# Four-layer graph network: later issue of loads that the first layer does not need, earlier issue of the adjacency

## The chip, the cores and the metric

The kernel runs on one core of one Trainium2 chip. The metric is the device time of one execution in microseconds (us). The core has five engines that run in parallel, each through its own instructions in order: TensorE (PE, matrix products), VectorE (DVE), ScalarE (ACT), GpSimd (POOL) and SyncE (SP). Here every load, store and on-chip copy by DMA is issued by SP. An engine waits for another, or for a DMA, at a semaphore.

## The reference

`x` is 16 batches of 512 nodes with 256 features; `adj` is one 512 x 512 adjacency for all of them. Four layers follow, each with a residual and a layer norm:

```
x = layernorm(x + L0(x, adj))     # masked multi-head attention, 8 heads of 32
x = layernorm(x + L1(x, adj))     # deg * (x Wi.T + b) + adj @ (x Wj.T)
x = layernorm(x + L2(x, adj))     # graph attention: softmax over neighbours of leaky(e_src + e_dst)
x = layernorm(x + L3(x, adj))     # as L1, other weights
# in L0: q, k, v = h @ W.T + b;  scores = q k.T / sqrt(32), -inf where adj == 0
#        out = softmax(scores) v @ Wo.T + bo
```

## The kernel before

**Tiling.** A batch is worked on as four tiles of 128 nodes. Each fp32 operand of a product is split into two fp16 halves (`_h`, `_l`, or `w_hi`, `w_lo`), and a product is three matmuls. For the scores of head h, the fp16 halves of q and k are laid over 96 partitions in `qkp`. This is the pack: twelve DMAs from `qk16` to `qkp` for the four heads of one half c of the features, three for each head.

**Order.** Nothing is scheduled at run time. Tables (`WHEN`, `FIRST`, `LAST`) give each step of each engine a number, a batch takes 2048 numbers, and each engine goes through its numbers in turn, so that up to four batches overlap. For the first two batches `FIRST` holds own numbers. At one number the order in `step` decides.

**The start of the program.** SP first issues the nine weights, with the first `xt` (x transposed) and the bias column behind wq and wk, then the adjacency (`stage_adj`, which lies in the space of `zm`), its transpose (`stage_adjT`, in that of `eT`), w2 again as rows (`wg`), and five rows of 256 numbers, each spread over 128 partitions (`a_src`, `a_dst`, `bo`, `b1`, `b3`). Behind them stand the load of `xr` (x as rows) for batch 0, that of `xt` for batch 1, and then the packs.

**Who needs what.** ACT: `other_weights` (L658) turns seven of the nine weights into `w_hi` as one instruction and waits for all seven; it stands ahead of the three `qk_high` steps (L689). POOL: `split_qk` (L588) makes the low half of q and k from that. SP: `pack` (L507) of half 0 waits for both halves of q and k. DVE: the third `evict_qk` (L853) waits until POOL has released the q buffer that it rewrites; then come the mask from `stage_adj` (L791, `setup_before_attention`) and `w_lo` of the other weights (L799, two instructions). PE: the first `v` product waits for the first of these two, then the scores of units 0 and 1 for the three packs of head 0, then the second `v` product, then unit 2 (L1086 in the trace; L1117 is the helper that all side products share). A unit is one tile of one head: scores on PE, `row_max` on DVE (L845, writes `z`), `exp_scores` on ACT (L665), a transposition on PE (L1093), `evict_pt` on ACT (L676). After unit 8, DVE runs `setup_later(2)` (L805 to L807), which waits until `wg` and all five rows have landed (`row_loaded`, six times 16). After unit 19 it copies `stage_adjT` (L819).

Of the kernel before, what the change touches and what calls it, by code (L numbers as in the profile page):

```python
# [13 lines left out]
P = 128  # L14
# [44 lines left out]
}  # L59
FIRST = [  # L60
    {
        "sync": {"load_xt": [53], "pack": [3522, 3885], "load_xr": [631], "store": [9425], "turn_x1": [5928, 5990],
                 "turn_x2": [6426, 6475], "turn_e": [7409, 7634, 7729, 7787], "turn_x3": [8082, 8368]},
        "gpsimd": {"scale_xt": [28], "split_xt": [236], "split_qk": [1390, 1448, 1975, 2663], "shift_xr": [4621],
                   "split_x1": [5401], "add_bias1": [5455], "split_x2": [6622], "split_x3": [7902], "add_bias3":
                   [8166], "e_low": [6867, 7266, 7331, 7401], "rsqrt": [5218, 5930, 7864, 9407]},
# [181 lines left out]
def build(nc, x, xT, adj, adjT, wts, w_gat, a_src, a_dst, b_col_in, b_out, b_layer, out):  # L248
    B, N, D = x.shape
# [14 lines left out]
    with ExitStack() as ctx:  # L264
# [3 lines left out]
        def sem(name):  # L268
            return ctx.enter_context(nc.semaphore(name))
# [85 lines left out]
        setup_act = sem("setup_act")  # L355
        setup_dve = sem("setup_dve")
        w_ready, b_ready, bo_ready = sem("w_ready"), sem("b_ready"), sem("bo_ready")
        qk_w_loaded, w_loaded, adj_loaded, row_loaded, b_qkv_loaded = (
            sem("qk_w_loaded"), sem("w_loaded"), sem("adj_loaded"), sem("row_loaded"), sem("b_qkv_loaded"))
        empty_step, power0_ready = sem("empty_step"), sem("power0_ready")  # L360
        b_col_ready, mask_ready = sem("b_col_ready"), sem("mask_ready")
        xt_loaded, xr_loaded, stored = sem("xt_loaded"), sem("xr_loaded"), sem("stored")
# [106 lines left out]
        @block.sync  # L469
        def _(sp):  # L470
            order = {n: i for i, n in enumerate(names)}
            for n in ("q", "k", "v", "o", "1i", "1j", "2", "3i", "3j"):
                sp.dma_start(stage_w[:, order[n]],
                             wts[order[n]].rearrange("(c p) o -> p c o", p=P)).then_inc(qk_w_loaded if n in "qk" else w_loaded, 16)
                if n == "k":
                    sp.dma_start(xt[:], xT[0].rearrange("(c p) n -> p c n", p=P)).then_inc(xt_loaded, 16)
                    sp.dma_start(b_col[:], b_col_in).then_inc(b_qkv_loaded, 16)
            sp.dma_start(stage_adj, adj.rearrange("(t p) j -> p t j", p=P)).then_inc(adj_loaded, 16)
            sp.dma_start(stage_adjT, adjT.rearrange("(t p) j -> p t j", p=P)).then_inc(adj_loaded, 16)
            sp.dma_start(wg, w_gat.rearrange("(c p) o -> p c o", p=P)).then_inc(row_loaded, 16)  # L480
            for to, row in ((ab[:, 0, :], a_src), (ab[:, 1, :], a_dst), (bo_row[:], b_out),
                            (b_row[:, 0, :], b_layer[0]), (b_row[:, 1, :], b_layer[1])):
                sp.dma_start(to, row.unsqueeze(0).broadcast_to([P, D])).then_inc(row_loaded, 16)

            def load_xt(b):
                if isinstance(b, int) and b == 0:
                    return
                sp.wait_ge(xt_hi, count(1, b))
                sp.wait_ge(xt_lo, count(1, b))
                sp.dma_start(xt[:], xT[b].rearrange("(c p) n -> p c n", p=P)).then_inc(xt_loaded, 16)  # L490

            def load_xr(b):
                sp.wait_ge(y0_ready, count(2, b))
                sp.dma_start(xr[:], x[b].rearrange("(t p) d -> p t d", p=P)).then_inc(xr_loaded, 16)

            def pack(b, c):

                split = early(sp, count(4, b, 2 * c + 2))
                scored = early(sp, count(UNITS, b - 1, UNITS // 2 * (c + 1)))
                sp.wait_ge(setup_pool, 1)  # L500
                sp.wait_ge(qk_hi, split)
                sp.wait_ge(qk_lo, split)
                sp.wait_ge(s_done, scored)
                blocks = (slice(1, 3), slice(0, 3, 2), slice(1, 4, 2))
                for g in range(4):
                    for r in range(3):
                        sp.dma_start(qkp[DH * r:DH * r + DH, :, 4 * c + g, :],  # L507
                                     qk16[DH * g:DH * g + DH, c, blocks[r], :]).then_inc(packed[4 * c + g], 16)

            def turn_x(b, L, w):  # L510

                sp.wait_ge((x_hi, x_lo)[w][L], count(1, b + 1))
                sp.wait_ge(xT_used[L], count(2, b))
                sp.dma_start_transpose(t_[L][:, w].rearrange("p t c n -> p (t c) n"),
                                       x_split[L][:, w].rearrange("p t d -> p (t d)")).then_inc(x_turned[L], 16)

            def turn_e(b, t):

                sp.wait_ge(e_hi, count(NT, b, t + 1))
                sp.wait_ge(e_lo, count(NT, b, t + 1))  # L520
                sp.wait_ge(yo_done, count(2, b))
                sp.dma_start_transpose(eT[:, :, :, P * t:P * t + P].rearrange("p w k q -> p (w k) q"),
                                       e_split[:, t % 2].rearrange("p w n -> p (w n)")).then_inc(e_turned[t % 2], 16)

            def store(b):
                sp.wait_ge(ln_ready[3], count(NT, b + 1))
                sp.dma_start(out[b].rearrange("(t p) d -> p t d", p=P), res[3][:]).then_inc(stored, 16)

            def step(j):
                at = "sync"  # L530
                for slot in range(SLOTS):
                    for _, b in due(j, slot, at, "load_xt"):
                        load_xt(b)
                    for c, b in due(j, slot, at, "pack"):
                        pack(b, c)
                    for _, b in due(j, slot, at, "load_xr"):
                        load_xr(b)
                    for _, b in due(j, slot, at, "store"):
                        store(b)
                    for w, b in due(j, slot, at, "turn_x3"):  # L540
                        turn_x(b, 3, w)
                    for t, b in due(j, slot, at, "turn_e"):
                        turn_e(b, t)
                    for w, b in due(j, slot, at, "turn_x2"):
                        turn_x(b, 2, w)
                    for w, b in due(j, slot, at, "turn_x1"):
                        turn_x(b, 1, w)

            run_steps(sp, step)
            sp.wait_ge(stored, 16 * B)  # L550

# [228 lines left out]
        def _(dve):  # L780
# [6 lines left out]
                                     ALU.mult, ALU.subtract).then_inc(w_ready, 1)  # L787

            def setup_before_attention():
                dve.wait_ge(adj_loaded, 32)  # L790
                dve.tensor_scalar(mask[:], stage_adj, 0.0, FAR, ALU.is_equal, ALU.mult).then_inc(mask_ready, 1)  # L791
                dve.wait_ge(mask_ready, 1)

            def setup_later(part):
# [13 lines left out]
                elif part == 3:  # L808
                    dve.wait_ge(setup_dve, 2)
                    dve.tensor_scalar(deg_s[:], deg[:], 1.0 / WS, None, ALU.mult).then_inc(setup_dve, 1)  # L810

                    dve.tensor_reduce(edges[:, 0, :], edge, AX.X, ALU.add).then_inc(empty_step, 1)
                    dve.wait_ge(empty_step, 1)
                    dve.reciprocal(edges[:, 1, :], edges[:, 0, :]).then_inc(empty_step, 1)
                    dve.wait_ge(empty_step, 2)
                    dve.tensor_scalar(power0[:], edges[:, 1, :], 0.0, -0.5, ALU.mult, ALU.add).then_inc(power0_ready, 1)
                elif part == 4:
                    dve.wait_ge(empty_step, 1)
                    dve.tensor_copy(aT[:], stage_adjT).then_inc(setup_dve, 1)  # L819
                elif part == 5:  # L820

                    for i in range(2):
                        for c in range(NC):
                            dve.tensor_tensor_reduce(zs[:, 0, 0:D], wg[:, c, :], ab[:, i, :], 1.0, 0.0,
                                                     ALU.mult, ALU.add, wa[:, i, c:c + 1]).then_inc(setup_dve, 1)
                            dve.wait_ge(setup_dve, 5 + 2 * i + c)
                    dve.tensor_scalar(wab_h[:], wa[:], WS, None, ALU.mult).then_inc(setup_dve, 1)
                    dve.wait_ge(setup_dve, 9)
                    dve.scalar_tensor_tensor(wab_l[:], wa[:], WS, wab_h[:], ALU.mult, ALU.subtract).then_inc(setup_dve, 1)
                elif part in (6, 7):  # L830

                    i, L = ((0, 1), (1, 3))[part - 6]
                    for t in range(NT):
                        last = dve.tensor_scalar(deg_b[L][:, t, :], b_row[:, i, :], deg[:, t:t + 1], XS,
                                                 ALU.mult, ALU.mult)
                    last.then_inc(b_ready, 1)
# [473 lines left out]
```

## Time and profile before

| what | value |
|---|---|
| time, median of 3 runs (lowest, highest) | 1186.94 us (1186.91, 1189.65) |
| the profiled execution, its own time | 1186.98 us |
| span of its instructions | 1184.9 us |
| PE / DVE / ACT / POOL busy | 93% / 89% / 77% / 44% |
| mean granted TensorE clock | 0.983 |
| DMA | 99.56 MB, mean 84 GB/s |

The span reaches from the first to the last instruction, and 2.1 us of the profiled execution's time lie outside it. The busy shares are averages over the whole program, 16 batches long. The change touches the first 60 us, so the rows further down come from there. In the profile an idle time is put down to what ended it, and "issue" means that the profile shows no other instruction or DMA that ended it.

### The profile page before, as it was taken

What the parts mean: (1) busy time and instruction counts of PE and PEld (TensorE: products, weight loads), DVE (VectorE), ACT (ScalarE), POOL (GpSimd) and SP (SyncE); (2) the same over time, 40 slices, a digit from 0 to 9 for tenths busy, and PEclk for the clock granted to TensorE, in tenths of its full rate; (3) what the DMA queues carried; (4) which work ended last, traced back from release to release, by engine and by line L of the source; (5) the groups of instructions that cost most, each with busy time, mean ns of one, the idle gap of its engine ahead of it and who ended that gap; (6) DMA issues with size and microseconds to landing.
All of it is one profiled execution on the core that took longest, in us unless ns stands there. A gap on an engine that the chain in (4) does not pass through costs nothing. (4 is left out here: it accounts for less than half of the span.)

```text
span 1184.9 us, 29145 instructions
## 1 busy us (share of the span) xinstructions
PE 1106.2 (93%) x9536; PEld 789.0 (67%) x9536; DVE 1052.3 (89%) x2751; ACT 915.2 (77%) x2051; POOL 525.2 (44%) x407
## 2 busy tenths in 40 slices
PE   3899999999999999999999999999999999999754
PEld 1466676766777677677777777677777766776542
DVE  3887999999999898999999899999989999999773
ACT  3898978869888887978888797888879787878220
POOL 3214454553536354454626445453635345352522
PEclk8999999999999999999999999999999999999977
DMA  8114334443434444353434445243434424252431
GB/s 261 30 44 90 68 64 92 92 99 55 91 81 89 92 89 98 64 115 66 81 91 81 99 68 129 47 103 77 98 74 98 100 46 103 42 107 37 90 58 49
DMA packets 225716, 99.56 MB, mean 84 GB/s; under 512 B 176288, under 2 KB 220448, under 8 KB 225568
## 3 DMA queue, kind: packets, MB, share of 16 engines
q1 hardware_dynamic: 225568, 97.70, 39.0%
q8 instruction: 79, 1.29, 0.5%
q14 instruction: 69, 0.57, 0.2%
HBM read 22.15 MB, written 8.39 MB: 26 GB/s over the span
## 5 line engine op out<-in xcount | busy, mean ns | idle before, releaser
L665 ACT ACTIVATE p<-z,nmax 128x512 f32<-128x512 f32 x512 | 368.5, 721 | 33.4 <-DVE nmax L845 26.0
L845 DVE CUSTOM_DVE_ANT_0 z<-s_ps,mask 128x512 f32<-128x512 f32 x512 | 346.4, 683 | 36.8 <-issue 26.8
L676 ACT ACTIVATE pT<-pt_ps 128x512 f32<-128x512 f32 x512 | 300.0, 592 | 94.8 <-PE pt_ps L1093 90.7
L1093 PE MATMUL pt_ps<-ident,p 128*128 128x128 f32 x2048 | 309.2, 275 | 4.1 <-ACT pT L676 3.8
L1093 PEld LDWEIGHTS pt_ps<-ident,p 128*128 128x128 f32 x2048 | 240.2, 141 | 76.5 <-issue 32.5
L1086 PE MATMUL s_ps<-qkp 96*128 96x512 f16 x512 | 193.5, 384 | 15.0 <-DVE nmax L845 10.3
L601 POOL TENSOR_TENSOR x_split<-res,x_split 128x1024 f16<-128x1024 f32 x48 | 102.7, 2140 | 151.7 <-ACT x_split L713 151.7
L588 POOL TENSOR_TENSOR qk<-qk 128x512 f16<-128x512 f32 x64 | 76.4, 1194 | 174.4 <-ACT qk L689 174.1
L900 DVE TENSOR_SCALAR res<-res,mv,rstd 128x256 f32<-128x256 f32 x256 | 135.4, 580 | 15.9 <-POOL rstd L619 15.9
L1108 PE MATMUL o_ps<-pT,v 128*32 128x256 f32 x2048 | 136.0, 385 | 0.2 <-ACT pT L676 0.2
L1117 PE MATMUL side_ps<-aT,x_split 128*128 128x512 f16 x512 | 122.2, 383 | 9.8 <-POOL x_split L601 9.4
L606 POOL TENSOR_TENSOR e_split<-e,e_split 128x512 f16<-128x512 f32 x64 | 79.0, 1238 | 69.5 <-ACT e_split L738 68.7
L1117 PE MATMUL side_ps<-wh,eT 128*128 128x256 f16 x768 | 92.0, 278 | 14.2 <-issue 10.2
L665 ACT ACTIVATION_READ_ACCUMULATOR p<-z,nmax 128x1 f32 x512 | 101.4, 198 | 0.0
L888 DVE BATCH_NORM_STATS2 stats<-res 128x6 f32<-128x256 f32 x256 | 96.4, 418 | 4.4
L1117 PEld LDWEIGHTS side_ps<-wh,eT 128*128 128x128 f16 x768 | 76.3, 100 | 28.8 <-issue 14.2
L1117 PEld LDWEIGHTS side_ps<-aT,x_split 128*128 128x128 f16 x512 | 49.9, 98 | 65.5 <-issue 14.2
L1108 PEld LDWEIGHTS o_ps<-pT,v 128*32 128x32 f32 x2048 | 53.9, 109 | 54.7 <-issue 27.2
L1117 PE MATMUL side_ps<-w_hi,ax 128*128 128x256 f16 x512 | 87.0, 272 | 2.1 <-DVE ax L905 2.0
L570 POOL TENSOR_TENSOR xt_l<-xt,xt_h 128x1024 f16<-128x1024 f32 x16 | 35.4, 2215 | 103.3 <-ACT xt_h L682 103.3
L713 ACT ACTIVATE x_split<-res 128x1024 f16<-128x1024 f32 x48 | 50.8, 1057 | 39.4 <-DVE res L900 39.0
L596 POOL TENSOR_TENSOR res<-res,deg_b 128x1024 f32<-128x1024 f32 x32 | 76.4, 2387 | 0.4
(108 smaller groups left out, 2149.8 us busy)
## 6 DMA issues: line engine op xcount, KB each, us to landing
qkp<-qk SPq DMA_DIRECT2D x384, 64.0 KB, 2.0
xt<-xT SPq DMA_DIRECT2D x16, 512.0 KB, 4.0
xr<-x SPq DMA_DIRECT2D x16, 512.0 KB, 5.0
out<-res SPq DMA_DIRECT2D x16, 512.0 KB, 2.9
zm<-adj SPq DMA_DIRECT2D x1, 1024.0 KB, 8.5
eT<-adjT SPq DMA_DIRECT2D x1, 1024.0 KB, 10.7
eT<-e_split SPq DMA_TRANSPOSE x64, 3.2
x1T<-x_split SPq DMA_TRANSPOSE x32, 3.4
```

The lines of the kernel that those rows point to most:

```text
L588: pool.tensor_tensor(qk16[:, c, LOW[w], :], qk[:, n % 2, :], qk16[:, c, HIGH[w], :], ALU.subtract).then_inc(qk_lo, 1)
L601: pool.tensor_tensor(x_split[L][:, 1], res[L][:], x_split[L][:, 0], ALU.subtract).then_inc(x_lo[L], 1)
L606: pool.tensor_tensor(e_split[:, t % 2, 1, :], e[:, t % 2, :], e_split[:, t % 2, 0, :], ALU.subtract).then_inc(e_lo, 1)
L665: act.activation(p[:, u % RING, :], z[:, u % RING, :], ACT.Exp, bias=nmax[:, u:u + 1], scale=-1.0, accum_out=sum_p[:, sum_column(u):sum_co ...
L676: act.activation(pT[:, grp % 2, g, :, P * (t % 2):P * (t % 2) + P], pt_ps[u % 2][:].rearrange("p (k q) -> p k q", k=NT), ACT.Copy).then_in ...
L845: dve.tensor_tensor_reduce(z[:, u % RING, :], s_ps[u % 2][:], mask[:, t, :], -SCORE, -FAR, ALU.add, ALU.min, nmax[:, u:u + 1]).then_inc(z_ ...
L888: dve.bn_stats(stats[:, L, t, :], src[:, t, :]).then_inc(st_ready[L], 1)
L900: dve.tensor_scalar(dst[:, t, :], src[:, t, :], mv[:, L, t, 0:1], rstd[:, L, t:t + 1], ALU.subtract, ALU.mult).then_inc(ln_ready[L], 1)
L1086: pe.matmul(s_ps[u % 2][:], qkp[:, 0, h, P * t:P * t + P], qkp[:, 1, h, :], start=True, stop=True).then_inc(s_done, 1)
L1093: mm = pe.transpose(pt_ps[u % 2][:, P * k:P * k + P], p[:, u % RING, P * k:P * k + P], ident[:])
L1108: mm = pe.matmul(o_ps[DH * g:DH * g + DH, HALF * th:HALF * th + HALF], v[:, k, DH * h:DH * h + DH], pT[:, grp % 2, g, k, :], start=(k == 0 ...
L1117: mm = pe.matmul(dst, lhs, rhs, start=(n == 0), stop=(n == len(pairs) - 1))
```

## The change

In the table of SP for batch 0, `load_xr` moves from number 631 to 3886, one behind the pack of half 1 (3885), and a new step `late_loads` gets number 3523, one behind the pack of half 0 (3522). `late_loads` holds the transposed adjacency, `wg` and the five rows. The adjacency itself is issued right behind the bias column, ahead of the seven other weights. The transposed adjacency gets a semaphore of its own, for which DVE waits ahead of the copy.

```
-        "sync": {"load_xt": [53], "pack": [3522, 3885], "load_xr": [631], ...
+        "sync": {"load_xt": [53], "pack": [3522, 3885], "load_xr": [3886], ...
+                 "late_loads": [3523]},
...
                 if n == "k":
                     sp.dma_start(xt[:], xT[0].rearrange("(c p) n -> p c n", p=P)).then_inc(xt_loaded, 16)
                     sp.dma_start(b_col[:], b_col_in).then_inc(b_qkv_loaded, 16)
-            sp.dma_start(stage_adj, adj.rearrange("(t p) j -> p t j", p=P)).then_inc(adj_loaded, 16)
-            sp.dma_start(stage_adjT, adjT.rearrange("(t p) j -> p t j", p=P)).then_inc(adj_loaded, 16)
-            sp.dma_start(wg, w_gat.rearrange("(c p) o -> p c o", p=P)).then_inc(row_loaded, 16)
-            for to, row in ((ab[:, 0, :], a_src), (ab[:, 1, :], a_dst), (bo_row[:], b_out),
-                            (b_row[:, 0, :], b_layer[0]), (b_row[:, 1, :], b_layer[1])):
-                sp.dma_start(to, row.unsqueeze(0).broadcast_to([P, D])).then_inc(row_loaded, 16)
+                    sp.dma_start(stage_adj, adj.rearrange("(t p) j -> p t j", p=P)).then_inc(adj_loaded, 16)
+
+            def late_loads():
+                sp.dma_start(stage_adjT, adjT.rearrange("(t p) j -> p t j", p=P)).then_inc(adjT_loaded, 16)
+                sp.dma_start(wg, w_gat.rearrange("(c p) o -> p c o", p=P)).then_inc(row_loaded, 16)
+                for to, row in ((ab[:, 0, :], a_src), (ab[:, 1, :], a_dst), (bo_row[:], b_out),
+                                (b_row[:, 0, :], b_layer[0]), (b_row[:, 1, :], b_layer[1])):
+                    sp.dma_start(to, row.unsqueeze(0).broadcast_to([P, D])).then_inc(row_loaded, 16)
...
             def setup_before_attention():
-                dve.wait_ge(adj_loaded, 32)
+                dve.wait_ge(adj_loaded, 16)
...
                 elif part == 4:
                     dve.wait_ge(empty_step, 1)
+                    dve.wait_ge(adjT_loaded, 16)
                     dve.tensor_copy(aT[:], stage_adjT).then_inc(setup_dve, 1)
```

SP before, from the last weights to the packs of batch 0 (`zm` is the adjacency, `eT` its transpose, the first `x3T` is `wg`, `ax3` the rows b1 and b3):

```order
L473 DMA pT<-w3j 128x2x256
L478 DMA zm<-adj 128x4x512
L479 DMA eT<-adjT 128x4x512
L480 DMA x3T<-w2 128x2x256
L483 DMA x3T<-a_src 128x256
L483 DMA x3T<-a_dst 128x256
L483 DMA bo_row<-bo 128x256
L483 DMA ax3<-b1 128x256
L483 DMA ax3<-b3 128x256
L494 DMA xr<-x 128x4x256 [waits y0_ready]
L490 DMA xt<-xT 128x2x512 [waits xt_lo,xt_hi]
L507 DMA qkp<-qk16 32x2x512 [waits qk_lo,s_done,qk_hi,setup_pool]
```

SP now, from the last weight to the second pack of batch 0:

```order
L474 DMA pT<-w3j 128x2x256
L493 DMA xt<-xT 128x2x512 [waits xt_lo,xt_hi]
L510 DMA qkp<-qk16 32x2x512 [waits qk_lo,s_done,qk_hi,setup_pool]
L510 DMA qkp<-qk16 32x2x512 x11
L482 DMA eT<-adjT 128x4x512
L483 DMA x3T<-w2 128x2x256
L486 DMA x3T<-a_src 128x256
L486 DMA x3T<-a_dst 128x256
L486 DMA bo_row<-bo 128x256
L486 DMA ax3<-b1 128x256
L486 DMA ax3<-b3 128x256
L510 DMA qkp<-qk16 32x2x512 [waits qk_lo,s_done,qk_hi,setup_pool]
```

Seven loads now stand between the first twelve packs and the next twelve, and `xr` has gone behind those. On DVE the order is the same in both programs; the place that waits for the rows, around unit 8, reads now:

```order
L851 ISA z,nmax<-s_ps0,mask 128x512 [waits p_ready,s_done,setup_pool]
L851 ISA nmax 128x1
L810 TENSOR_SCALAR bo_row<-bo_row 128x256 [waits row_loaded]
L811 TENSOR_SCALAR aT<-zm 128x2048
L812 TENSOR_REDUCE deg<-zm 128x4
L851 ISA z,nmax<-s_ps1,mask 128x512 [waits p_ready,s_done,setup_pool]
```

Nothing moved here but the line numbers (L805 of before is L810); what it waits for is issued later.

## Rows read from the trace of the kernel before

**Rows 1.** The page, busy time of each engine over the span
```profile
PE 1106.2 (93%) x9536; PEld 789.0 (67%) x9536; DVE 1052.3 (89%) x2751; ACT 915.2 (77%) x2051; POOL 525.2 (44%) x407
```

**Rows 2.** Stretches of 1 us: busy time by engine; last PEclk, DMA share, GB/s
```profile
14.00:15.00 1.00, 1.00 (x4) 0.34 (x3) 0.23 (x1) 1.00 (x1) 0.00 (x0) 1.00 1.04 383
...
19.00:20.00 1.00, 0.24 (x2) 0.00 (x0) 1.00 (x1) 0.40 (x1) 0.86 (x2) 1.00 0.40 103
```

**Rows 3.** Timeline of SP's queue: start us, length us, what is issued
```profile
6.77 0.47 SPq L478 DMA_DIRECT2D zm<-adj  x1
...
11.42 2.01 SPq L483 DMA_DIRECT2D ax<-b  x2
...
14.22 1.34 SPq L490 DMA_DIRECT2D xt<-xT  x1
19.50 8.54 SPq L507 DMA_DIRECT2D qkp<-qk  x12
```

**Rows 4.** DMA issues by short stretches: KB each, last us from issue to landing
```profile
zm<-adj SPq DMA_DIRECT2D x1, 1024.0 KB, 8.5
...
bo_row<-bo SPq DMA_DIRECT2D x1, 128.0 KB, 8.3
...
ax<-b SPq DMA_DIRECT2D x1, 128.0 KB, 11.5
...
xt<-xT SPq DMA_DIRECT2D x1, 512.0 KB, 13.7
...
qkp<-qk SPq DMA_DIRECT2D x1, 64.0 KB, 7.3
...
qkp<-qk SPq DMA_DIRECT2D x5, 64.0 KB, 2.0
...
pT<-wq SPq DMA_DIRECT2D x1, 256.0 KB, 2.9
...
xt<-xT SPq DMA_DIRECT2D x1, 512.0 KB, 4.6
```

**Rows 5.** Timeline, ACT and POOL ahead of the first pack
```profile
12.57 3.19 ACT L658 ACTIVATE w_hi<-pT 128x3584 f16<-128x3584 f32 x1 [3.02 <-DMA pT<-w3j]
...
15.67 0.61 ACT L689 ACTIVATE qk<-qk 128x512 f16<-128x512 f32 x1
...
16.36 1.16 POOL L588 TENSOR_TENSOR qk<-qk 128x512 f16<-128x512 f32 x1 [4.61 <-ACT qk L689]
...
18.18 3.25 POOL L588 TENSOR_TENSOR qk<-qk 128x512 f16<-128x512 f32 x2 [0.67 <-ACT qk L689]
```

**Rows 6.** Timeline, DVE ahead of the first unit
```profile
8.39 1.21 DVE L784 SCALAR_TENSOR_TENSOR w_lo<-pT,w_hi 128x1024 f16<-128x1024 f32 x1
...
18.66 1.77 DVE L791 TENSOR_SCALAR mask<-zm 128x2048 bf16<-128x2048 int32 x1
...
20.46 4.79 DVE L799 SCALAR_TENSOR_TENSOR w_lo<-pT,w_hi 128x1024 f16<-128x1024 f32 x2
```

**Rows 7.** Timeline, PE and DVE from the first v product to unit 2
```profile
22.57 0.31 PE L1117 MATMUL side_ps<-w_hi,xt_h 128*128 128x256 f16 x1 [3.33 <-DVE w_lo L799]
...
28.56 1.04 PE L1086 MATMUL s_ps<-qkp 96*128 96x512 f16 x2 [3.34 <-DMA qkp<-qk]
...
29.31 0.69 DVE L845 CUSTOM_DVE_ANT_0 z<-s_ps,mask 128x512 f32<-128x512 f32 x1 [4.07 <-issue]
...
31.95 0.63 PE L1086 MATMUL s_ps<-qkp 96*128 96x512 f16 x1
...
32.72 0.69 DVE L845 CUSTOM_DVE_ANT_0 z<-s_ps,mask 128x512 f32<-128x512 f32 x1 [2.09 <-issue]
```

**Rows 8.** The first use of the rows on DVE, ACT behind it, and a stretch
```profile
38.05 0.29 DVE L805 TENSOR_SCALAR bo_row<-bo_row 128x256 f32<-128x256 f32 x1
...
42.31 0.72 ACT L665 ACTIVATE p<-z,nmax 128x512 f32<-128x512 f32 x1 [0.41 <-DVE nmax L845]
...
33.40:58.60 25.20, 19.63 (x136) 11.50 (x135) 24.04 (x54) 24.44 (x60) 6.56 (x5) 1.00 0.14 33
```

More of the change, by code:

```diff
@@ L61 @@
     {
-        "sync": {"load_xt": [53], "pack": [3522, 3885], "load_xr": [631], "store": [9425], "turn_x1": [5928, 5990],
-                 "turn_x2": [6426, 6475], "turn_e": [7409, 7634, 7729, 7787], "turn_x3": [8082, 8368]},
+        "sync": {"load_xt": [53], "pack": [3522, 3885], "load_xr": [3886], "store": [9425], "turn_x1": [5928, 5990],
+                 "turn_x2": [6426, 6475], "turn_e": [7409, 7634, 7729, 7787], "turn_x3": [8082, 8368], "late_loads":
+                 [3523]},
         "gpsimd": {"scale_xt": [28], "split_xt": [236], "split_qk": [1390, 1448, 1975, 2663], "shift_xr": [4621],
@@ L357, in build @@
         w_ready, b_ready, bo_ready = sem("w_ready"), sem("b_ready"), sem("bo_ready")
-        qk_w_loaded, w_loaded, adj_loaded, row_loaded, b_qkv_loaded = (
-            sem("qk_w_loaded"), sem("w_loaded"), sem("adj_loaded"), sem("row_loaded"), sem("b_qkv_loaded"))
+        qk_w_loaded, w_loaded, adj_loaded, adjT_loaded, row_loaded, b_qkv_loaded = (
+            sem("qk_w_loaded"), sem("w_loaded"), sem("adj_loaded"), sem("adjT_loaded"), sem("row_loaded"), sem("b_qkv_loaded"))
         empty_step, power0_ready = sem("empty_step"), sem("power0_ready")
@@ L535, in step @@
                         pack(b, c)
+                    for _, b in due(j, slot, at, "late_loads"):
+                        late_loads()
                     for _, b in due(j, slot, at, "load_xr"):
```

## The prediction, made before the changed kernel ran

> **What bounds the kernel now.** I read the page first: over the whole span PE is busy 93% and DVE 89% [rows 1], and no engine is far from the others. A change that leaves all work in place can therefore only save time where several engines stand still together. The second view, stretches of 1 us, shows where that is. Up to 18 us the DMA engines carry some 380 GB/s at full share; then they fall to 103 GB/s at a share of 0.40 [rows 2], although everything that was issued ahead of the packs is not down before 27.9 us (the second xt, issued at 14.22, lands 13.7 later) [rows 3, 4]. The third view, the timeline, shows who pays: PE waits 3.34 us for a pack and starts the first scores at 28.56, DVE has been idle for 4.07 us when it takes up unit 0 at 29.31, and for another 2.09 when it takes up unit 2 at 32.72 [rows 7]. From 33.4 to 58.6 us DVE is then busy for 24.04 and ACT for 24.44 of 25.20 us [rows 8]: both are tied to each other with next to no slack. So a gain up to 33 us goes on into the rest, and a stall put into the stretch behind it costs nearly its whole length. All that the change can do is move the time at which this dense stretch begins, and put holes into it.
>
> **Adjacency ahead of seven weights.** Before, the last of the seven, w3j, lands at 12.57, where ACT's w_hi begins [rows 5], and the adjacency at 6.77 + 8.5 = 15.27 [rows 3, 4]. The same bytes are in the queue up to there in the other order, so w3j lands at 15.27, 2.7 us later. That instruction takes 3.19 us and stands ahead of q's high half, which before began right behind it, at 15.67 [rows 5]. Now it begins at about 18.4. POOL's low half of q starts 0.7 us behind that and takes 1.16; the one of k, whose ACT step is through by then, follows at once, so both are done at 19.1 + 2 x 1.16 = 21.4. Before, the low half of k was done at 18.18 + 1.16 = 19.34 and the pack went out at 19.50 [rows 3, 5]. The pack now goes out at 21.5: a loss of 2.0 us. The mask, for which the adjacency was put forward, gains nothing, since before it started at 18.66 with the adjacency down for 3.4 us.
>
> **The queue ahead of the packs is empty.** Before, the pack issued at about 21.5 us needs 7.3 us to land, that is 28.8; packs issued between 59 and 62 us, with nothing in front, need 2.0 [rows 4]. Now 2.5 MB less are in front (transposed adjacency 1.05, wg 0.26, five rows 0.66, xr 0.52 MB), and the second xt should be down at about 18. Twelve packs take SP 7.2 to 7.8 us with an empty queue (0.6 to 0.65 each; before 8.54 [rows 3]). The third, which completes head 0, goes out at 22.7 and lands at 24.9, 3.7 us earlier than the 28.56 at which PE went on. The last, of head 3, lands at about 30.7, and unit 6 needs it later than that.
>
> **What is late next.** DVE. Its third q eviction waits for POOL's first low half, now done at 20.3 instead of 17.5, so it goes from 20.3 to 21.0 and the mask (1.77) from 21.0 to 22.8. Of the two w_lo, the first took 22.57 - 20.46 = 2.1 us beside a busy POOL; the same shape took 1.21 at 8.39 [rows 6]. The v product thus starts at 24.0 to 24.9 and DVE is free at 26.8 to 27.6. The first v product takes PE 2.65 us, so unit 0 is scored from 26.7 to 27.5 on and reaches DVE 0.75 later, at 27.4 to 28.3 instead of 29.31. From there to unit 2's scores it was 3.39 us (28.56 to 31.95, with the granted clock at 0.5, that is 1.2 GHz) [rows 7]. At the upper level of 2.4 GHz the same products take half, 1.7. That gives 28.4 to 30.9 for unit 2 against 31.95, a gain of 1.05 to 3.5; ACT cannot gain more than some 3, since exp, transposition and eviction of the first units must fit in. I take 2.3, from a clock that rises halfway. By itself the unlocked start is then worth 2.3 us, and DVE comes to the instruction that uses the rows, L805, at 38.05 - 2.3 = 35.75 [rows 8].
>
> **The rows, issued late.** Before, DVE found them down for 13 us: b3, the last, was issued at about 12.9 and landed 11.5 later, at 24.4 [rows 3, 4]. Now seven loads of 1.97 MB go out behind the twelve packs, from 21.5 + 7.6 = 29.1 on. No row shows this group alone, so I bound its end. Lower: the first weight took 2.9 us for 0.26 MB, hence 2.2 fixed and the rest at 383 GB/s [rows 2, 4]; 29.1 + 2.2 + 5.1 = 36.4. Middle: a lone xt took 4.6 us for 0.52 MB, the other 1.45 MB at 383 GB/s take 3.8; 29.1 + 8.4 = 37.5. Upper: before, this very group took from 15.27 to 24.4, of which the first 1.7 MB were down at 19.24 (bo, 10.94 + 8.3) and the last two rows took 5.2 us more at 0.40 of the DMA engines; 29.1 + 2.2 + 9.1 = 40.4. I take the middle, since it is the load alone in the queue. DVE then stands from 35.75 to 37.5, and the next unit, with ACT behind it (only 0.41 us of idle time there before [rows 8]), follows.
>
> A rule speaks against this part. The Trainium skill, "DMA: Bandwidth & Descriptors", section "Rules for kernel authors", says to issue a DMA early, compute, and wait for its semaphore late. The trace of before does just that (13 us in hand), and the change takes all of it away. The same page, section "Anatomy of one DMA — SWDGE (gpsimd) path", fits 2.0 us plus the bytes at 436 GB/s, for another issuing path than this one; as an estimate the group would be down at 29.1 + 6.5 = 35.6, just in time, and the sum would be -2.3 in place of -0.55. No row here reaches that rate.
>
> **Free parts** (times from the timeline, without rows here). The pack of half 1, before at 42.3, finds SP free: the seven issues of 0.5 us end at about 33. The xr load goes out behind those packs, at about 49, and lands some 5 us later, 4 ahead of its use by POOL at 57.7. The copy of the transposed adjacency comes at 54 and has 15 us in hand. Without that cover each would cost its lateness, one for one.
>
> **Sum.** The dense stretch resumes when the rows are down: 37.5 - 38.05 = -0.55 us. Against the profiled execution (span 1184.9, time 1186.98) that is 1186.4; its time lies 0.04 from the median of the runs, so the forecast is 1186.4 us. A difference under 0.3% (3.6 us) is about what a measurement of this kernel cannot tell from none.
>
> **Rivals.**
> 1. *The rows come in time.* At 36.4 or earlier: for it speaks that nothing else is in the queue; against, that rows with 1 KB pieces never ran at full rate alone. The gain is 1.7 to 2.5: 1184.4 to 1185.3. The page's fit ends here.
> 2. *The rows come late, slower than before.* The slow end of that group repeats (5.2 us for its last 0.26 MB). It decides from 38.05 on: behind that each us is lost. At 40.4: 1186.94 + 2.3 = 1189.3. For it speaks that it is the same group; against, that the first three rows came quickly.
> 3. *The empty queue does not speed up the packs.* Then the later pack start shows as it is, 28.56 + 2.0 = 30.6, and the time is 1188.9. Against: all later packs landed in 2.0 to 2.4 us.
> 4. *More than the sum.* A stall beyond 41.6, or one that also leaves PE at 1.2 GHz for long, gives 1190.5 and more; a dense stretch that closes up by more than 3.6 us gives 1183.4 and less.
>
> **Chances.** Forecast (rows down between 36.8 and 38.0; 1185.6 to 1186.9) 0.42; rival 1 0.25; rival 2 0.18; rival 3 0.04; rival 4 0.07 slower and 0.04 faster. Faster by over 0.3%: 0.04 plus a little of rival 1, 0.05. Slower: 0.07 plus the edge of rival 2, 0.09. Within: 0.86. The range goes from 1184.3 (most of rival 1) to 1189.6 (most of rivals 2 and 3), and leaves out about 0.15.
>
> **What would show it.** In the profile of the changed kernel: ACT's long w_hi begins near 15.3; the first pack goes out near 21.5 and packs land in 2 to 2.5 us; DVE takes up unit 0 between 27.4 and 28.3 and unit 2 near 30.4 instead of 32.72; L810 (L805 of before) begins near 37.5 with an idle time of 1 to 2 us ahead of it; the 33.4 to 58.6 stretch keeps its order, and its shift is found again in the last instruction. The prediction is wrong if the pack goes out at 19.5 as before, if DVE does not wait at L810, or if the shift at 60 us is not the one at the end.

## The result, and the profile after

| | before | changed |
|---|---|---|
| median of 8 runs | 1187.52 us (1186.37 to 1189.65) | 1191.17 us (1189.74 to 1192.71) |
| profiled execution, span | 1184.9 us | 1189.3 us |
| mean granted TensorE clock | 0.983 | 0.978 |

The ratio is 1.0030, with a 95% interval of 1.0019 to 1.0041: slower by 3.65 us, where 0.55 us faster was forecast. The measured time lies outside the stated range (1184.3 to 1189.6).

The timeline of the changed kernel shows nearly every step of the forecast at its place, and one that is not. First ACT, SP's queue and DVE up to unit 2 (start us, length us, engine, line; in brackets the idle time and what ended it). Against [rows 5 to 7]: ACT's long instruction starts 2.6 us later, the pack goes out at 21.33 instead of 19.50, yet DVE takes up unit 0 1.46 us and unit 2 3.21 us earlier than before.

```profile
15.12 3.19 ACT L663 ACTIVATE w_hi<-pT 128x3584 f16<-128x3584 f32 x1 [6.10 <-DMA pT<-w3j]
21.33 7.79 SPq L510 DMA_DIRECT2D qkp<-qk  x12
29.16 0.59 SPq L482 DMA_DIRECT2D eT<-adjT  x1
32.21 0.94 SPq L486 DMA_DIRECT2D ax<-b  x2
20.20 0.75 DVE L859 TENSOR_SCALAR qk<-side_ps,b_col 128x512 f32<-128x512 f32 x1 [2.65 <-POOL qk L593]
22.29 5.63 DVE L804 SCALAR_TENSOR_TENSOR w_lo<-pT,w_hi 128x1024 f16<-128x1024 f32 x2
27.85 0.68 DVE L851 CUSTOM_DVE_ANT_0 z<-s_ps,mask 128x512 f32<-128x512 f32 x1
29.51 0.69 DVE L851 CUSTOM_DVE_ANT_0 z<-s_ps,mask 128x512 f32<-128x512 f32 x1 [0.37 <-issue]
```

The same timeline at the place that waits for the rows, with ACT behind it, the answer to [rows 8]:

```profile
34.31 0.69 DVE L851 CUSTOM_DVE_ANT_0 z<-s_ps,mask 128x512 f32<-128x512 f32 x1
42.01 0.29 DVE L810 TENSOR_SCALAR bo_row<-bo_row 128x256 f32<-128x256 f32 x1 [7.00 <-DMA ax<-b]
45.55 0.68 DVE L851 CUSTOM_DVE_ANT_0 z<-s_ps,mask 128x512 f32<-128x512 f32 x1
46.27 0.72 ACT L670 ACTIVATE p<-z,nmax 128x512 f32<-128x512 f32 x1 [7.57 <-DVE nmax L851]
```

DVE has finished unit 8 at 35.0 us and stands for 7.00 us until b3, the last row, has landed. Unit 9 begins at 45.55, where it was 41.59 before: 3.04 us gained ahead of the wait, 7.00 lost in it, net +3.96. The output of batch 0 is issued at 228.99 instead of 224.57 and the last one at 1186.02 instead of 1181.59. So the shift is 4.4 us at 229 us and 4.4 at the end: once made in the first 60 us, nothing gives it back. (The profiled pair differs by 4.4, the medians by 3.65.)

The third view, stretches of 1 us in the changed kernel (busy time by engine, then PEclk, DMA share, GB/s), shows what the rows do in the queue:

```profile
32.00:33.00 1.00, 0.91 (x5) 0.24 (x3) 1.00 (x3) 1.00 (x5) 0.00 (x0) 1.00 1.05 403
34.00:35.00 1.00, 1.00 (x10) 0.90 (x8) 1.00 (x4) 1.00 (x3) 0.00 (x0) 1.00 1.07 369
36.00:37.00 1.00, 0.35 (x3) 0.38 (x4) 0.00 (x0) 1.00 (x3) 0.00 (x0) 1.00 0.17 33
38.00:39.00 1.00, 0.64 (x3) 0.68 (x4) 0.00 (x0) 0.70 (x2) 0.97 (x1) 0.50 0.32 71
40.00:41.00 1.00, 0.00 (x0) 0.00 (x0) 0.00 (x0) 0.00 (x0) 0.00 (x0) 0.50 0.95 85
```

The transposed adjacency runs at 370 to 400 GB/s and is down at 29.16 + 5.7 = 34.9. `wg` is down at 29.8 + 5.6 = 35.4. Behind these only rows and, from 39.1, packs of the other half are in the queue, and from 36 to 41 us the rate is 33 to 87 GB/s. By the issues' own answers (KB each, us from issue to landing), the rows land at 35.8, 37.2, 39.0, about 40.5 and 42.0 (the last was issued at about 32.7 and took 9.3): one row of 128 KB every 1.4 to 1.8 us, some 85 GB/s.

```profile
eT<-adjT SPq DMA_DIRECT2D x1, 1024.0 KB, 5.7
x3T<-a_src SPq DMA_DIRECT2D x1, 128.0 KB, 5.4
x3T<-a_dst SPq DMA_DIRECT2D x1, 128.0 KB, 6.3
bo_row<-bo SPq DMA_DIRECT2D x1, 128.0 KB, 7.3
```

PE stands with DVE, and its granted clock goes from 1.00 to 0.50 (2.4 to 1.2 GHz) at about 38 us, while PE is mostly idle; it is back at 1.00 at 52, where PE had been at work again from 46.3 on. That cost little here: the next setup step on DVE (L815) begins 4.79 us late, but takes 0.72 us instead of 1.56, and unit 14, at 52.85 instead of 48.89, is late by the same 3.96 us as unit 9. Behind it DVE waits 0.86 us for a product of PE, where it was 0.59 before, and a copy (L825) takes 1.62 us instead of 1.22; by 62 us the shift is 4.5. Whether the lower clock made that last half us is not shown.

### The profile page after: what moved, and what is told of

Same layout as the page of the kernel before. It is cut to its first block and busy times, and to the rows that moved or that the text cites. A ratio compares the mean times of both kernels' runs of the same rounds, so it can differ in the third digit from the quotient of the medians.

```text
span 1189.3 us, 29146 instructions
## 1 busy us (share of the span) xinstructions
PE 1110.1 (93%) x9536; PEld 790.8 (66%) x9536; DVE 1051.8 (88%) x2751; ACT 915.0 (77%) x2051; POOL 525.9 (44%) x407
## 2 busy tenths in 40 slices
DMA packets 225717, 99.56 MB, mean 84 GB/s; under 512 B 176289, under 2 KB 220449, under 8 KB 225569
## 5 line engine op out<-in xcount | busy, mean ns | idle before, releaser
L1123 PEld LDWEIGHTS side_ps<-wh,eT 128*128 128x128 f16 x768 | 76.4, 100 | 27.9 <-issue 11.1
```

The lines of the kernel that those rows point to most:

```text
L1123: mm = pe.matmul(dst, lhs, rhs, start=(n == 0), stop=(n == len(pairs) - 1))
```

## The experiments

Two questions stood open after the result. Is the wait for the rows the whole loss, or do the later weights (theory C) cost as well? And why are the rows so late: because 128 partitions read the same 1 KB of HBM (A1), or because of the bytes ahead of them in the queue (A2)? The eleven runs come in three sets (e1 to e4; e5 to e8; e3b, e5b and e9), each beside fresh runs of the kernel before. The ratios are to those; they are the recorded ones and differ from the quotient of the two medians by up to 0.0008. An idle time of "none" means that DVE came to bo_row without a wait.

| kernel | median us | before us | ratio (95%) | bo_row at us, idle ahead of it |
|---|---|---|---|---|
| changed kernel | 1191.17 | 1187.52 | 1.0030 (1.0019 to 1.0041) | 42.01, 7.00 |
| e1_adj_first | 1187.37 | 1187.15 | 1.0001 (0.9986 to 1.0015) | 37.81, none |
| e2_late_only | 1188.04 | 1187.15 | 1.0005 (0.9992 to 1.0019) | 40.65, 6.23 |
| e3_bo_own | 1183.24 | 1187.15 | 0.9975 (0.9964 to 0.9987) | 35.80, none |
| e4_rows_spread | 1186.03 | 1187.15 | 0.9997 (0.9986 to 1.0008) | 37.38, 2.61 |
| e5_late_bo_own | 1181.68 | 1187.85 | 0.9952 (0.9934 to 0.9970) | 32.22, none |
| e6_before_spread | 1182.26 | 1187.85 | 0.9957 (0.9942 to 0.9973) | 32.61, none |
| e7_late_bo_spread | 1182.40 | 1187.85 | 0.9955 (0.9940 to 0.9971) | 33.60, none |
| e8_rows_ahead | 1190.59 | 1187.85 | 1.0021 (1.0009 to 1.0034) | 41.96, 5.79 |
| e3b_bo_own | 1184.07 | 1187.13 | 0.9972 (0.9961 to 0.9983) | 35.65, none |
| e5b_late_bo_own | 1181.09 | 1187.13 | 0.9948 (0.9929 to 0.9967) | 33.15, none |
| e9_rows_early | 1183.35 | 1187.13 | 0.9974 (0.9963 to 0.9985) | 35.10, none |

### The two halves of the change, each alone

**e1_adj_first.**

```
                     sp.dma_start(b_col[:], b_col_in).then_inc(b_qkv_loaded, 16)
+                    sp.dma_start(stage_adj, ...).then_inc(adj_loaded, 16)
-            sp.dma_start(stage_adj, ...).then_inc(adj_loaded, 16)
-            sp.dma_start(stage_adjT, ...).then_inc(adj_loaded, 16)
+            sp.dma_start(stage_adjT, ...).then_inc(adjT_loaded, 16)
```

> Only one half of the change: the adjacency is issued ahead of the seven weights, its transpose, the rows and xr stay where they were, ahead of the packs. Theory A (the whole loss of the changed kernel is DVE's wait for the five rows, which cannot occur here): the pack goes out near 21.4 instead of 19.5, the first scores stay tied to the backlog near 28.6 to 29.3, DVE does not wait at bo_row, and the time is 0 to 0.8 us above before (ratio 1.000 to 1.001). Theory C (the later high halves of weights, q and k cost the time): about 3 us above before (ratio 1.003).

Measured: 1.0001. The pack goes out at 21.81, 2.3 us later than before, and unit 0 begins at 29.08 against 29.31: the backlog in the queue hides the whole delay. PE's wait for the pack, 3.34 us before [rows 7], has shrunk to 0.70.

```profile
21.81 28.43 SPq L507 DMA_DIRECT2D qkp<-qk  x24
28.33 1.03 PE L1087 MATMUL s_ps<-qkp 96*128 96x512 f16 x2 [0.70 <-DMA qkp<-qk]
29.08 0.69 DVE L846 CUSTOM_DVE_ANT_0 z<-s_ps,mask 128x512 f32<-128x512 f32 x1 [1.52 <-issue]
```

Theory C's 3 us lie outside the interval's upper end of 1.0015 (1.8 us). This holds for the kernel with its backlog; whether the later weights cost something without it, this run cannot tell.

**e2_late_only.** The changed kernel with the one line moved back:

```
-                    sp.dma_start(stage_adj, ...).then_inc(adj_loaded, 16)   # behind b_col
+            sp.dma_start(stage_adj, ...).then_inc(adj_loaded, 16)           # behind the nine weights
```

> Only the other half: transposed adjacency, wg, rows and xr late as in the changed kernel, but the adjacency behind the weights again. Theory A: the pack goes out at 19.5, the late loads from 27.2 on, and the last row lands 12.8 us later as in the changed kernel, at about 40.0; DVE waits there from about 33.5 on, and the next unit begins 2.0 us later than before: 1.5 to 2.5 us above before (ratio about 1.0017). Theory C: no loss, ratio 1.000 or less.

Measured: 1.0005, +0.6 us by the ratio, with +2.3 us in the profiled span. DVE stands for 6.23 us at bo_row; unit 9 begins at 44.19, 2.6 us later than before. The wait is there without the earlier adjacency. The pack goes out at 20.74, not at the expected 19.5: in this profile the first xt, too, was taken up 0.6 us later than before. The last row lands 12.1 us after the first late issue.

```profile
20.74 7.79 SPq L510 DMA_DIRECT2D qkp<-qk  x12
40.65 0.29 DVE L810 TENSOR_SCALAR bo_row<-bo_row 128x256 f32<-128x256 f32 x1 [6.23 <-DMA ax<-b]
```

The size expected (1.0017) lies inside the interval, and so does no loss; by time alone this run decides little against the kernel before. Against the changed kernel (1.0030), from which only the place of the adjacency differs, it is 0.0025 lower, 3 us: the earlier adjacency seems to cost in the changed kernel too. The two were not timed side by side, and their intervals touch; the comparison of e3b_bo_own with e5b_late_bo_own below is the better one.

### The wait taken away

**e3_bo_own.** What DVE needs at L810 is one row of the five and none of wg. That row is issued first, with its own semaphore; the rest is awaited ahead of its first use.

```
             def late_loads():
+                sp.dma_start(bo_row[:], b_out.unsqueeze(0).broadcast_to([P, D])).then_inc(bo_loaded, 16)
                 sp.dma_start(stage_adjT, ...).then_inc(adjT_loaded, 16)
...
                 elif part == 2:
-                    dve.wait_ge(row_loaded, 16 * 6)
+                    dve.wait_ge(bo_loaded, 16)
...
                 elif part == 5:
+                    dve.wait_ge(row_loaded, 16 * 5)
```

> The changed kernel with the row bo issued first of the late loads, under a semaphore of its own; DVE waits for it alone ahead of bo_row, and for wg and the four other rows ahead of their first use, some 20 us later. Theory A: bo lands near 32.5, DVE does not wait at bo_row (it comes there at 35), the shift of -3.0 us of unit 8 stays to the end: 1184.5 against 1187.5, ratio 0.9965 to 0.998. Theory C or a loss from TensorE's lower clock elsewhere: ratio 1.000 or above.

Measured: 0.9975, and 0.9972 when repeated. DVE passes bo_row at 35.80 without a wait (timeline of e3_bo_own), and the kernel is 3 us faster than before.

```profile
29.50 0.58 SPq L482 DMA_DIRECT2D bo_row<-bo  x1
35.18 0.69 DVE L853 CUSTOM_DVE_ANT_0 z<-s_ps,mask 128x512 f32<-128x512 f32 x1
35.80 0.29 DVE L811 TENSOR_SCALAR bo_row<-bo_row 128x256 f32<-128x256 f32 x1
39.33 0.68 DVE L853 CUSTOM_DVE_ANT_0 z<-s_ps,mask 128x512 f32<-128x512 f32 x1
```

Between the changed kernel and this one lie 0.0055 of the time, 6.5 us, and the wait removed was 7.00; the two intervals leave some 2 us of room. So the wait accounts for the loss against before, and what the change gains ahead of it goes through to the end: 2.25 us at bo_row in this profile (35.80 against 38.05), 3.0 at the end by the ratio.

### Why the rows are late

**e4_rows_spread.** Same DMAs, same order, same bytes; only the source in HBM holds 128 equal rows.

```
-                    sp.dma_start(to, row.unsqueeze(0).broadcast_to([P, D])).then_inc(row_loaded, 16)
+                    sp.dma_start(to, row).then_inc(row_loaded, 16)
+        return np.broadcast_to(np.asarray(a), (P, D)).copy()    # for a_src, a_dst, bo, b1, b3
```

> The changed kernel, but each of the five rows is read from an array of 128 equal rows in HBM, so that every partition reads bytes of its own; same bytes moved, same order, same waits. Theory A1 (the five rows are slow because 128 reads of the same 1 KB go at 85 GB/s): the last row lands near 37 instead of 42, DVE's wait shrinks from 7.0 to about 2 us, ratio 0.9995 (-0.6 us). Theory A2 (they are late because of what is ahead of them in the queue, or because of their 1 KB pieces): they land at 42 again, ratio 1.003 as for the changed kernel.

Measured: 0.9997; the wait shrinks to 2.61 us and the last row is down at 37.4, 8.46 us after the first late issue (28.92), where it was 12.85. The prediction's price for the group, 8.4 us, is thus right for rows that are spread. In stretches of 1 us (columns as above) the rows now run at the rate of everything else:

```profile
34.00:35.00 1.00, 1.00 (x10) 0.81 (x8) 0.77 (x4) 1.00 (x3) 0.00 (x0) 1.00 1.09 380
35.00:36.00 1.00, 0.25 (x2) 0.00 (x0) 0.00 (x0) 1.00 (x5) 0.00 (x0) 1.00 1.05 356
36.00:37.00 1.00, 0.30 (x3) 0.33 (x4) 0.00 (x0) 1.00 (x3) 0.00 (x0) 1.00 0.18 59
```

A1 holds, and A2 falls: nothing ahead of the rows was changed. Nor were the pieces: the profile counts 220448 DMA packets under 2 KB here and 220449 in the changed kernel. Why the same source bytes are slow to read, no run tells.

**e8_rows_ahead.** The other test of A2: the transposed adjacency, 1.05 of 1.97 MB, moves from the front of the late loads to their end.

```
             def late_loads():
-                sp.dma_start(stage_adjT, ...).then_inc(adjT_loaded, 16)
                 sp.dma_start(wg, ...).then_inc(row_loaded, 16)
                 for to, row in (...):
                     sp.dma_start(to, row.unsqueeze(0).broadcast_to([P, D])).then_inc(row_loaded, 16)
+                sp.dma_start(stage_adjT, ...).then_inc(adjT_loaded, 16)
```

> The changed kernel with the transposed adjacency issued behind wg and the rows instead of ahead of them: 1.05 of 1.97 MB less in front of the rows. Theory A1 (five rows at 1.5 us each, whatever is ahead): the last row lands near 39.8, DVE waits 4.8 us instead of 7.0, ratio 1.001. Theory A2 (volume ahead of them at some 380 GB/s): all rows are down by 34, no wait, ratio 0.9975.

Measured: 1.0021. With about half of the bytes gone from in front of them, the last row still lands 11.95 us after the first late issue (30.01 to 41.96), against 12.85 in the changed kernel. My 9.8 us from 1.5 us a row were too few: the rows land at 33.7, 35.8, 37.6, 39.6 and 42.0, about 2 us apart, while the DMA engines show a full share at a sixth of their rate (e8_rows_ahead, stretches of 1 us):

```profile
35.00:36.00 1.00, 1.00 (x8) 0.89 (x9) 1.00 (x3) 1.00 (x4) 0.00 (x0) 1.00 1.24 75
37.00:38.00 1.00, 0.00 (x0) 0.00 (x0) 0.00 (x0) 1.00 (x4) 0.00 (x0) 1.00 1.11 60
```

**e6_before_spread.** The kernel before with nothing moved, only its rows spread as in e4_rows_spread.

> The kernel before, with nothing moved; only each of the five rows is read from an array of 128 equal rows in HBM. Theory A1 (128 reads of one 1 KB piece are slow, and it is they that hold the queue ahead of the packs): the rows are down by about 20 instead of 24.4, the second xt by 23 instead of 27.9, the pack's first head by 24, PE and DVE are then held by w_lo until 25.2 and unit 0 begins near 26: about -3 us, ratio 0.997 to 0.998. Theory A2 (the backlog is the volume of bytes ahead of the packs): unit 0 at 29.3 as before, ratio 1.000.

Measured: 0.9957, 5 us faster than before without moving one load, and more than the 3 us expected. The queue, which fell to 103 GB/s at 19 us [rows 2], now carries 345 to 367 GB/s until 22 us, and unit 0 begins at 25.53 with no idle time ahead of it (stretch and timeline of e6_before_spread):

```profile
19.00:20.00 1.00, 0.98 (x5) 0.25 (x3) 1.00 (x2) 0.49 (x1) 0.70 (x1) 1.00 1.10 350
20.00:21.00 1.00, 0.00 (x0) 0.00 (x0) 0.97 (x2) 0.14 (x1) 0.78 (x1) 1.00 1.11 367
25.53 0.68 DVE L845 CUSTOM_DVE_ANT_0 z<-s_ps,mask 128x512 f32<-128x512 f32 x1
```

The second xt is down at 14.0 + 9.2 = 23.2 instead of 27.9. So the part of the backlog that held up unit 0, which the change set out to remove, was made by the five rows, 0.66 MB of the 6.9 ahead of the packs, and not by the volume of the loads.

**e9_rows_early.** The changed kernel, with wg and the rows issued behind the weights, ahead of the second xt; only the transposed adjacency and xr stay late.

> The changed kernel, but wg and the five rows are issued behind the weights as before; only the transposed adjacency (1 MB) and xr (0.5 MB) stay late. The rows alone (1.5 us each) then fill the queue from 15.3 to about 23.5 and the second xt is down near 25. Theory A: no wait at bo_row; the packs, issued from 21.4 on, complete head 0 near 26 to 27, unit 0 begins at 28 to 28.5: -1 to -2.5 us, ratio 0.998 to 0.999. If the bytes taken out of the way matter more than the slow rows, the ratio is that of e3_bo_own, 0.9975.

Measured: 0.9974, as fast as e3_bo_own, which is the number put down for "bytes matter more". Behind the weights the rows took less than I had put down: the second xt, behind all five, was down at 12.3 + 8.7 = 21.0 rather than 25, ahead of the first pack. Early rows cost nothing here because the pack, at 21.45, comes later than they end (b3 is down at about 19.7). In both kernels the queue is empty before the packs go out, so this run does not tell bytes from slow rows; e6_before_spread does.

### What the earlier adjacency is worth, and a version that beats both

**e5_late_bo_own** is e3_bo_own with the adjacency behind the weights again; **e7_late_bo_spread** has the spread rows on top.

> The late loads and the own semaphore for bo, as in e3_bo_own, but with the adjacency behind the seven weights, as before the change. Theory A: w3j is down 2 to 2.7 us sooner, the pack goes out between 19.5 and 20.7 instead of 21.4, and DVE does not wait at bo_row; the shift at unit 8 is -3.5 to -4.5 us and stays: ratio 0.9962 to 0.9972. If putting the adjacency forward is worth something in itself, the ratio is above the 0.9975 of e3_bo_own.

> e5_late_bo_own with the rows read from 128 equal rows. Theory A: nobody waits for the rows any more in e5_late_bo_own, so a quicker row is worth nothing: the same time as e5_late_bo_own within 0.1%. If their slow landing still costs elsewhere (the second packs and xr stand behind them), it is 0.5 us or more below.

Measured: 0.9952 and 0.9955. By its ratio e5_late_bo_own is 5.7 us below before and about 9.3 below the changed kernel. That is more than was expected (0.9962 to 0.9972), and DVE comes to bo_row 5.8 us earlier than before (4.9 when repeated), not 3.5 to 4.5. It is the fastest kernel of the study together with e6_before_spread and e7_late_bo_spread, from which the intervals do not tell it apart. Quicker rows add nothing that can be measured where nobody waits for them. To see what the adjacency does, e3 and e5 were repeated side by side on one chip:

> e3_bo_own again, on the same chip as e5b_late_bo_own, to see what the earlier adjacency is worth once nobody waits for the rows. Both theories: ratio to before 0.9965 to 0.9985, as the first time.

> e5_late_bo_own again, beside e3b_bo_own. If the adjacency ahead of the seven weights delays the first pack by 2 to 2.7 us and nothing hides it any more, this kernel is 1 to 2.7 us quicker than e3b_bo_own (0.001 to 0.0023 of the time). If w_lo on VectorE is what holds unit 0 in both, they are equal within 0.5 us.

Measured: 1184.07 and 1181.09 us, ratios 0.9972 and 0.9948. The intervals just overlap (0.9961 against 0.9967), but both pairs go the same way, by 2.7 and 2.8 us. The first pack and unit 0 come 2.5 us earlier (e3b_bo_own, then e5b_late_bo_own), and 3.05 us in the first pair:

```profile
22.06 7.78 SPq L511 DMA_DIRECT2D qkp<-qk  x12
28.58 0.68 DVE L853 CUSTOM_DVE_ANT_0 z<-s_ps,mask 128x512 f32<-128x512 f32 x1
```

```profile
19.56 7.79 SPq L511 DMA_DIRECT2D qkp<-qk  x12
26.07 0.68 DVE L853 CUSTOM_DVE_ANT_0 z<-s_ps,mask 128x512 f32<-128x512 f32 x1
```

With the backlog gone, putting the adjacency forward is a plain loss: the seven weights are later by its transfer, and the mask waits for POOL, not for the adjacency. Theory C was thus right about a cost and wrong about what made the changed kernel slower than before.

## Why the prediction was wrong

**Adjacency ahead of seven weights: right.** w_hi forecast at 15.27, came at 15.12; the pack forecast at 21.5, came at 21.33. That this costs some 2 us once nothing hides it was said, and e5b_late_bo_own against e3b_bo_own shows 2.8 by the ratios, 2.5 in the first pack.

**The empty queue: right.** In the changed kernel packs land in 2.0 us at the median, and PE no longer waits for one. Rival 3 falls with it.

**What is late next: right.** w_lo on DVE decides. Unit 0 was forecast between 27.4 and 28.3 and came at 27.85. Its scores began on PE at 26.94, as forecast; the two w_lo took 5.63 us, against 4.79 before, and held DVE until 27.9 instead of 26.8 to 27.6, so that they and not the scores released unit 0. Unit 2 was forecast near 30.4 and came at 29.51, since the second v product ran wholly at 2.4 GHz (0.11 us apart, against 0.21 before), where I had taken half. In e3_bo_own, whose start is the same, the clock does rise in the middle of that product, and unit 2 comes at 30.66. DVE was through with unit 8 at 35.0 (forecast 35.75), a gain of 3.04 us instead of 2.3. That difference is no larger than that between profiles: in the changed kernel, e3_bo_own, e3b_bo_own, e4_rows_spread and e8_rows_ahead, which share the start, DVE comes to bo_row between 34.8 and 36.2, a gain of 1.9 to 3.3.

**The rows, issued late: the step that failed, by its size.** The sum priced the group at 8.4 us from its first issue (down at 37.5), from a lone xt load and 383 GB/s for the rest; it took 12.85 (42.01). Its upper bound, 11.3, was too low as well. The wait was 7.00 us, not 1.75, and 7.00 - 3.04 = 3.96 us is the loss. What went wrong is the row used for the price: xt and the weights give every partition bytes of its own, the five rows give all 128 the same 1 KB. The trace of before had the sign of it: b1 lands 1.8 us behind bo and b3 3.4 behind b1, and the DMA share falls to 0.40 while they are on their way [rows 2, 4]. The upper bound was made from these two, with the three others priced as quick. I took that as a worst case, because the three rows ahead of them landed 0.4 to 0.5 us apart. e4_rows_spread (8.46 us for the same group, spread) and e6_before_spread show that it was the cost of the rows themselves. Why some of them look quick where weights and adjacency share the queue with them (before, e9_rows_early) stays open; no run tells it.

**A rule that spoke against the change: right.** "Issue the DMA early, do compute, wait on its semaphore late" (the Trainium skill, "DMA: Bandwidth & Descriptors", "Rules for kernel authors") spoke against this change, and the traces agree: 13 us in hand became 7 us of waiting. With bo's own wait (e3_bo_own) bo is down at 29.5 + 3.8 = 33.3 and used at 35.80, which is 2.5 us in hand. The fit that the Trainium skill gives for another issuing path (same page, "Anatomy of one DMA — SWDGE (gpsimd) path": 2.0 us plus the bytes at 436 GB/s; the group down at 35.6 by my estimate) is 6.4 us short of the 42.0 that the trace shows. It has a term for bytes and none for how many partitions read the same ones.

**Rivals and chances.** What happened has the mechanism of rival 2 (the rows late, slower than before; 0.18), with its deciding point at 38.05 right, and the size of the slower half of rival 4 (0.07): the rows were down at 42.01, beyond its 41.6, and 1191.17 us lies beyond its 1190.5. PE was also at 1.2 GHz from 38 to 51 us, but e3_bo_own leaves the loss to the wait. Slower by over 0.3% had 0.09 in all. The gain of rival 1 is what e3_bo_own gives, 3.0 us by the ratio where 1.7 to 2.5 stood. The signs named for the profile were the right ones: the wait at L810, of 1 to 2 us in the forecast and of 7 in the trace, tells it alone, and the shift at 60 us is the one at the end within half a us.

**Free parts: right.** The packs of half 1, xr and the copy of the transposed adjacency waited for nothing that was moved.

## What to carry to other kernels

Before a load is moved behind others, look up the first instruction that waits for it and everything that shares its semaphore: here one row of 128 KB was needed at 35 us and six loads had to be down. Price a transfer from a row with the same access pattern, not from one of the same size; a row spread over all partitions from one copy in HBM ran at a quarter to a sixth of the rate of the others. And when a queue runs at half its rate or less with work in it, ask which transfer is slow before moving the others out of its way: spreading five small sources in the kernel before (e6_before_spread, 0.9957) gave nearly as much as the best order of the loads found here (0.9948 and 0.9952).

## What the runs showed of the hardware that was not expected

- Reading one 1 KB piece of HBM into 128 partitions, five times in a row, took 1.4 to 2.4 us for each 128 KB (changed kernel, e8_rows_ahead); stretches of 1 us with such rows under way carried 33 to 85 GB/s, with a DMA share between 0.17 (changed kernel, alone in the queue) and 1.24 (e8_rows_ahead, the transposed adjacency queued behind them). The same DMAs from 128 copies of that piece ran at 356 to 380 GB/s in e4_rows_spread. In e5_late_bo_own the single row issued ahead of the other late loads landed 3.9 us after its issue, in e7_late_bo_spread, spread, 2.3.
- In the changed kernel the granted clock was at 0.50 from about 38 us on, after PE had been mostly idle since 35, and still at 0.50 until 51, though PE was at work again from 46.3. DVE and ACT set the pace there: the shift was 3.96 us at unit 9 and 4.4 at the end, so the low clock cost half a us at most.
- The same kernel differs from run to run in the first microseconds: POOL took up the first xt between 6.71 and 8.12 us (e3_bo_own and e3b_bo_own, which are the same kernel). The first pack then differed by 0.38 us between these two, and by 0.93 between e5_late_bo_own and e5b_late_bo_own. Times from single profiles of two kernels are to be compared with about 1 us of doubt.
